# Root of the third norm on VectorE, builds and copies of the first chunk moved within the tile loop, and a wait cut in two

### Which function is being tuned?

```python
x = x + attention0(layernorm(x))            # 2 x 1024 tokens of 128 features
x = x + experts(layernorm(x))               # 8 experts, the best 2 of each token
x = x + attention1(layernorm(x))            # the third norm is this one
x = x + dense(layernorm(x))

def layernorm(x, eps=1e-05):
    return (x - mean(x)) / sqrt(var(x) + eps)

def attention1(h):                          # 16 heads, 16 features for q and k, 64 for v
    q, k, v = h @ Wq.T, h @ Wk.T, h @ Wv.T
    A = tril(taylor_exp(q) . taylor_exp(k)) # 1 + s + s*s/2 of the scaled score s
    y = A . v
    y = y * rsqrt(mean(y * y) + 1e-05) * g_weight
    return y @ Wo.T
```

### What was edited?

The reciprocal root of the third norm's first two chunks is taken on VectorE, by a guess from the bits and three Newton steps, chunk by chunk, and no longer by ScalarE's Ln and Exp for both at once. Additions, statistics, normalisation and turning of chunk 0 are placed at other steps of the loop; builds 0 and 1 are made at steps 15 and 16 and not 19 and 20. Their twelve first copies are issued by SyncE's queue two at a time behind the stores of tiles 40 to 45; before, nine followed the store of tile 43 and three were issued by ScalarE. ScalarE loads the table for Exp once, behind the loop. In pair 1 TensorE waits for the copies of builds 0 and 1 ahead of item 0 and for those of builds 2 and 3 ahead of item 4; before, for all four ahead of item 0.

```diff
+    def vector_rstd(self, dve, c, chained):
+        nc, b = self.nc, self.b
+        s = slice(TPC * c, TPC * (c + 1))
+        dve.wait_ge(self.moments, TPC * (c + 1))
+        value, guess, square = (b["root"][:, n, :] for n in range(3))
+        bits = lambda ap: ap.bitcast(I32)
+        chained(dve, nc.vector.tensor_scalar(value, b["mv"][:, s, 1], LN_EPS, None, ALU.add))
+        chained(dve, nc.vector.tensor_scalar(bits(square), bits(value), 1, None, ALU.arith_shift_right))
+        chained(dve, nc.vector.tensor_scalar(bits(guess), bits(square), -1.0, float(ROOT_BITS), ALU.mult, ALU.add))
+        for n in range(3):
+            chained(dve, nc.vector.tensor_tensor(square, guess, guess, ALU.mult))
+            chained(dve, nc.vector.scalar_tensor_tensor(out=square, in0=square, scalar=-0.5, in1=value,
+                                                             op0=ALU.mult, op1=ALU.mult))
+            if n < 2:
+                chained(dve, nc.vector.scalar_tensor_tensor(out=guess, in0=square, scalar=1.5, in1=guess,
+                                                                 op0=ALU.add, op1=ALU.mult))
+        nc.vector.scalar_tensor_tensor(out=b["rstd"][:, s], in0=square, scalar=1.5, in1=guess,
+                                       op0=ALU.add, op1=ALU.mult).then_inc(self.rstd, 1)
...
-    KEY_PART = 3
-
-    def first_copies(self, queue):
-
-        queue.wait_ge(self.s_lo, 1)
-        self.copy_group(queue, 0, 0, self.s_group[0])
-        queue.wait_ge(self.s_lo, 2)
-        self.copy_group(queue, 1, 0, self.s_group[0], range(self.KEY_PART))
-
-    def first_key_copies(self, queue):
-
-        queue.wait_ge(self.s_lo, 2)
-        self.copy_group(queue, 1, 0, self.s_group[0], range(self.KEY_PART, len(PRODUCTS1)))
+    STEP = 2
+
+    def first_copies(self, queue, step):
+
+        m, k = divmod(self.STEP * step, len(PRODUCTS1))
+        queue.wait_ge(self.s_lo, m + 1)
+        self.copy_group(queue, m, 0, self.s_group[0], range(k, k + self.STEP))
...
-    COPY_AFTER = 2 * SLOT_TILES - 3
+    COPY_AFTER = SLOT_TILES + 17
...
-    ADDS = {6: 0, 7: 1, 8: 2, 9: 3, 11: 4, 12: 5, 14: 6, 15: 7}
-    STATISTICS, RSTD, NORMALISE, TURN = {10: 0, 15: 1}, 16, {17: 0, 18: 1}, {18: 0, 19: 1}
-    BUILD = {19: 0, 20: 1, 21: 2, 22: 3}
+    ADDS = {6: 0, 8: 1, 9: 2, 10: 3, 13: 4, 14: 5, 15: 6, 16: 7}
+    STATISTICS, ROOTS, NORMALISE, TURN = {11: 0, 17: 1}, {12: 0, 18: 1}, {13: 0, 19: 1}, {14: 0, 20: 1}
+    BUILD = {15: 0, 16: 1, 21: 2, 22: 3}
...
-            if n == COPY_AFTER:
-                operands.first_copies(sp)
+            if n >= COPY_AFTER:
+                operands.first_copies(sp, n - COPY_AFTER)
...
-                if s == RSTD:
-                    nc.scalar.preload_act_table_set(LN_EXP)
-                    next_norm.scalar_rstd_several(act, 0, 2)
-                    router.scalar_exp(act, 1)
...
-        operands.first_key_copies(act)
         operands.scalar_middle(act, 3)
+        nc.scalar.preload_act_table_set(LN_EXP)
+        router.scalar_exp(act, 1)
...
+                if s in ROOTS:
+                    next_norm.vector_rstd(dve, ROOTS[s], router.chained)
...
-            if g == 1:
-                for m in range(operands.FIRST):
-                    operands.wait_copied(pe, m)
-            elif g and g % GROUP_PAIRS == 0:
+            if g > 1 and g % GROUP_PAIRS == 0:
...
+                if g == 1 and i in (0, LAST[0]):
+                    for m in range(2):
+                        operands.wait_copied(pe, 2 * (i // LAST[0]) + m)
...
-        nc.scalar.preload_act_table_set(LN_EXP)
         for g in range(2 * PAIRS):
```

More of the change, by code:

```diff
@@ L31 @@
 LN_EPS = 1e-5
+ROOT_BITS = 0x5f3759df
 BELOW = -3.0e38
@@ L82, in __init__ @@
         self.normed, self.turned, self.done, self.low = sem("normed"), sem("turned"), sem("xnT"), sem("low")
-        self.late = None
+        self.late, self.logged = None, 0
     def row(self, t):
@@ L126, in scalar_rstd @@
         nc.scalar.activation(b["logv"][:, s], b["mv"][:, s, 1], ACT.Ln, bias=b["eps"][:, 0:1]).then_inc(self.logv, 1)
-        act.wait_ge(self.logv, c + 1)
+        self.logged += 1
+        act.wait_ge(self.logv, self.logged)
         nc.scalar.activation(b["rstd"][:, s], b["logv"][:, s], ACT.Exp, scale=-0.5).then_inc(self.rstd, 1)
@@ L135, in scalar_rstd_several @@
         nc.scalar.activation(b["logv"][:, s], b["mv"][:, s, 1], ACT.Ln, bias=b["eps"][:, 0:1]).then_inc(self.logv, n)
-        act.wait_ge(self.logv, c + n)
+        self.logged += n
+        act.wait_ge(self.logv, self.logged)
         nc.scalar.activation(b["rstd"][:, s], b["logv"][:, s], ACT.Exp, scale=-0.5).then_inc(self.rstd, n)
+    def vector_rstd(self, dve, c, chained):
[16 more added lines that the diff above has]
+                                       op0=ALU.add, op1=ALU.mult).then_inc(self.rstd, 1)
     def vector_copy(self, dve, c, banks):
@@ L578, in build @@
             "rstd": sb("rstd", [P, TILES]), "eps": sb("eps", [P, 1]), "ident": sb("ident", [P, P]),
-            "one": sb("one", [P, 1]),
+            "one": sb("one", [P, 1]), "root": sb("root", [P, 3, TPC]),
         }
```

### What did one profiled run look like?

How to read it: one execution, slowest core, us unless ns; L and a number is a source line. 1 busy time by engine, 2 the same in 40 slices (tenths; PEclk the granted TensorE clock), 3 DMA queues, 4 the chain that set the end, 5 groups by cost and what they waited for, 6 DMA issues and landing times.

```text
span 868.5 us, 15736 instructions
## 1 busy us (share of the span) xinstructions
PE 802.1 (92%) x5578; PEld 311.3 (36%) x5578; DVE 667.0 (77%) x1121; ACT 580.2 (67%) x1031; POOL 297.4 (34%) x337
## 2 busy tenths in 40 slices
PE   5799999999999999979998859999999998999897
PEld 2122222232222223336655312233225532322496
DVE  5999999989999998545466649877885589778543
ACT  4059999989989998844436437767774486577522
POOL 2014033503000221637061636645643265335300
PEclk9569999999999999989999869999999999999999
DMA  2301313300224000032431565500320064000001
GB/s 61 43 2 26 56 39 65 54 2 17 30 89 141 3 2 2 23 98 81 112 83 31 110 89 72 74 2 5 87 55 1 1 86 61 1 1 1 0 2 49
DMA packets 44557, 38.15 MB, mean 44 GB/s; under 512 B 6208, under 2 KB 43008, under 8 KB 44416
## 3 DMA queue, kind: packets, MB, share of 16 engines
q1 hardware_dynamic: 41784, 32.38, 18.5%
q0 software_dynamic: 2048, 4.20, 1.9%
q10 hardware_dynamic: 648, 0.56, 0.5%
HBM read 14.50 MB, written 9.18 MB: 27 GB/s over the span
## 4 chain that ended last, share of the span: by engine, by line
PE 32%; DVE 7%; issue 5%; POOL 3%; ACT 3%; SPq 3%; DMA 2%; ACTq 0%; DVEq 0%; POOLq 0%
PE bank L1795 10%; PE pair L1777 5%; PE bank L1816 3%; SPq L499 3%; PE pair L1474 3%; ACT probs L1871 2%; PE pair L2060 2%; PE bank L1808 2%; PE bank L556 2%; DVE probs L1944 2%; POOL tokens L393 2%; PE bank L1490 1%; PE bank L2074 1%; DVE probs L1939 1%; DMA first_arena<-early 1%
## 5 line engine op out<-in xcount | busy, mean ns | idle before, releaser
L1160 DVE TENSOR_REDUCE tops<-pair 128x1 f32<-128x1024 f32 x256 | 295.9, 1218 | 17.4 <-PE pair L839 14.6
L1055 ACT ACTIVATE probs<-bank 128x512 f32<-128x512 f32 x512 | 275.8, 596 | 34.2 <-PE bank L862 29.7
L1871 ACT ACTIVATE probs<-pair 128x1024 f32<-128x1024 f32 x192 | 151.9, 807 | 84.3 <-PE pair L1777 81.8
L871 PE MATMUL bank<-probs,v_op 128*32 128x256 f32 x2048 | 164.7, 394 | 5.1 <-ACT work L1068 5.1
L839 PE MATMUL pair<-k_op,first_arena 56*128 56x512 bf16 x480 | 149.2, 393 | 4.6 <-DVE tops L1160 2.7
L862 PE MATMUL bank<-first_arena,k_op 59*128 59x512 bf16 x480 | 148.1, 382 | 0.0
L1944 DVE TENSOR_SCALAR probs<-probs 128x1024 f32<-128x1024 f32 (+3 forms) x160 | 113.3, 716 | 22.7 <-ACT probs L1871 22.3
L1795 PE MATMUL bank<-probs,xnT 128*64 128x512 f32 (+3 forms) x512 | 118.4, 541 | 2.0 <-DVE probs L1944 1.8
L1939 DVE SCALAR_TENSOR_TENSOR probs<-probs,tri 128x256 f32<-128x256 f32 x128 | 76.9, 601 | 39.3 <-ACT probs L1871 38.1
L1707 POOL TENSOR_TENSOR square_sb<-work 128x512 f32<-128x512 f32 x32 | 37.5, 1173 | 136.8 <-ACT work L1880 136.7
L871 PEld LDWEIGHTS bank<-probs,v_op 128*32 128x32 f32 x2048 | 40.5, 108 | 110.2 <-ACT probs L1055 72.2
(11 more groups left out here) (214 smaller groups left out, 1022.0 us busy)
## 6 DMA issues: line engine op xcount, KB each, us to landing
second_arena<-parts SPq DMA_DIRECT2D x48, 128.0 KB, 4.2
first_arena<-parts SPq DMA_DIRECT2D x36, 96.0 KB, 3.3
first_arena<-parts SPq DMA_DIRECT2D x49, 64.0 KB
sorted_y<-work SPq DMA_DIRECT2D x46, 64.0 KB, 1.5
first_arena<-early SPq DMA_DIRECT2D x12, 96.0 KB, 7.1
first_arena<-parts SPq DMA_DIRECT2D x33, 32.0 KB, 2.0
x<-x_in SPq DMA_DIRECT2D x4, 256.0 KB, 3.2
gate_up_sb<-gate_w SPq DMA_DIRECT2D x8, 128.0 KB, 4.3
```

Of the source, the lines that this page charges most:

```text
L871: mm = nc.tensor.matmul(banks[2][32 * h:32 * h + 32, cols], v_op[:, tile, :], probs[:, 2 * (kt % 2) + h // 2, h % 2, cols], start=(kt == 0 ...
L1055: nc.scalar.activation(probs[:, 2 * (kt % 2) + h // 2, h % 2, :], bank[:, :], ACT.Exp, scale=SCALE0 / COPIES0).then_inc(s_exp, 1)
L1160: nc.vector.tensor_reduce(tops[:, u, t, h:h + 1], pair_banks[turn % 2][:, :, :], axis=AX.XY, op=ALU.max).then_inc(s_red, 1)
L1871: nc.scalar.activation(probs[:, i % 4, :, q0:CH], pair_banks[i % 2][:, :, q0:CH], ACT.Square, bias=1.0, scale=0.25).then_inc(s_square, 1)
```

### What were the times without the change?

| | |
|---|---|
| time, median of 3 runs | 871.93 us (869.85 to 872.57) |
| the profiled execution | 870.27 us |
| its span in the trace | 868.5 us |
| PE (TensorE) busy | 802.1 us, 92% |
| DVE (VectorE) busy | 667.0 us, 77% |
| ACT (ScalarE) busy | 580.2 us, 67% |
| POOL (GpSimd) busy | 297.4 us, 34% |
| chain that ended last, SPq L499 (issue of operand copies) | 3% of the span |

### Did it help?

New time over old: 0.9908, so faster.

The changed kernel takes 863.14 us (median of 5 runs, 861.07 to 865.0) against 871.93 us before (median of 5 in the same session, 868.62 to 872.57). The ratio is 0.9908, with a 95% interval from 0.988 to 0.9937: 8.8 us sooner by the medians. The profiled execution of after has a span of 859.3 us against 868.5 us, 9.2 us less.

What follows compares the result with a forecast made beforehand. The prediction took SyncE's queue of 36 copies, up to the last landing, as the bound; that landing about 1.5 us sooner and the split wait start pair 1's fifth score some 9.5 us sooner, giving 862.3 us, range 858.5 to 867.0.

Steps and rivals of the forecast that it cites:

- The end of this stretch set by the copies of the one queue: After the last tile result, SyncE's queue issues 36 operand copies, 0.64 us each; pair 1's first scores wait for the last landing.
- The run of 36 copies 1 to 3 us sooner, and with it the last landing 1.5 us sooner: On SyncE's queue, first copies go two by two behind six stores; the 36 start earlier, the last lands near 512 us.
- Two Newton chains of 3.1 us each: VectorE in the tile loop: 12 dependent operations a chain at 0.26 us; loop ends 1 us sooner to 3 us later.
- The fifth score of pair 1 at 512 us, set by the last copy: On TensorE, scores 0 to 3 run while the last twelve copies land; the fifth starts about 512 instead of 521.76 us.
- 9.5 us carried to the end: The fifth score's gain of some 9.5 us, which TensorE, busy over 90% afterwards, keeps to the kernel's end.
- The other outcome named, 876 us: Chains add all 6.3 us to the loop, and middle copies land so late that the split wait earns nothing.

### Why was the prediction right?

The forecast was 862.3 us, in a range of 858.5 to 867.0; measured were 863.14 us. The main cause is the wait of pair 1 cut in two. The kernel before let TensorE idle 8.84 us ahead of pair 1's first scores for the landing of 36 copies, though the first four of these scores read only what the first 24 had brought. With this cut alone, and everything else as before, the kernel took 862.51 us against 870.59 us for the kernel before beside it, ratio 0.9906 (0.9883 to 0.9928); the full change has 0.9908 (0.988 to 0.9937). With everything but the cut it took 868.25 us, ratio 0.9976.

The steps, one by one:

- **The end of this stretch set by the copies of the one queue: right for the kernel before; but it was their landing, not their issue.** With the joint wait kept, pair 1 still stood 5.16 us for the last copy, and the whole kernel moved by what that landing moved: 2.9 us in the wait's end, 2.9 us in the span. The forecast counted the copies by their issue, 0.64 us each. In the kernel before the last issue was done at 506.0 us, but the time from issue to landing had grown to a median of 5.2 us for the middle twelve copies and 7.1 us for the last twelve, and the last landed at 513.2 us. The share of the DMA engines was 0.90 from 490 to 500 us and 1.13 from 500 to 510 (a sum of the packets' times, which can pass 1). So the transfers lagged behind the issue.
- **The run of 36 copies 1 to 3 us sooner, and with it the last landing 1.5 us sooner: the start a little too much, the landing too little.** The run started at 481.81 us against 482.71, 0.90 us sooner, and its last issue ended 0.4 us later than before; yet the last copy landed at 510.1 us against 513.2, 3.1 us sooner. In the traces this goes with the gathers of the second batch, which use the same DMA engines and wait for the last stores; in the kernel before the last two stores stood behind nine copies. Start of the first gather, and time from the last copy's issue to its landing: cut alone 485.24 and 7.5 us, roots on ScalarE 484.67 and 6.5, kernel before 484.60 and 7.8, joint wait kept 482.99 and 5.2, full change 482.45 and 4.3. That the earlier gathers are the reason is not shown; no run moved them alone.
- **Two Newton chains of 3.1 us each (6.2 us in all; the forecast wrote 6.3), the loop ending 1 us later: close.** The steps follow each other at 0.20 us and not at 0.26; the chains took 2.5 and 3.25 us, the second with one operation of 1.08 us that took 0.17 us in the first. The loop ended 0.34 us later. With the roots on ScalarE at the same steps it ended 3.2 us later than with the chains.
- **The fifth score of pair 1 at 512 us, set by the last copy: the time right, the limiter wrong.** It started at 511.30 us, but without any wait: the last copy had landed 1.2 us sooner. TensorE reached it from 505.14 us through its own work, 6.16 us against 8.20 us before. The granted clock was 1.00 in this stretch; before it was 0.72 on average, behind the 8.84 us of idle time at a clock of 0.50; so 2.04 of the 10.46 us won at the fifth score are the clock given back. That the two limits lay so close together is partly luck. Only with the cut on the old schedule was there a stop ahead of this score, 1.90 us until 513.68.
- **9.5 us carried to the end: a little too much.** 10.46 us were won at the fifth score. Then TensorE stood 2.98 us for VectorE's operation on the scores, which was late because its additions of gathered rows took 1.3 us each instead of 0.36 (see the last section), and 7.3 us were left at the ninth score. Up to 546 us the kernel before then lost 1.7 us in four short waits that the changed kernel did not have at these places, so that 9.1 us were left at the first scores of the other arena, and were kept to the last ones.
- **The other outcome named, 876 us, with the loop longer by the full 6.3 us and the middle twelve copies too late: it did not come.** The loop ended 0.34 us later, and the first score of pair 1 waited for no copy.

What stays open is whether the rest of the change pays anything once the wait is cut. In the profiles the first scores of the other arena start at 563.6 us with the full change and at 565.9 us with the cut alone, 2.3 us apart, as are the last ones (799.5 and 801.8 us). These are not the 2.38 us by which the fifth score started sooner with the full change: at the ninth score 0.21 us of them were left (520.09 against 520.30 us). The rest came later, where with the cut alone TensorE stood 0.65 and 0.81 us for VectorE and then ran at a granted clock of 0.50 from 536.2 to 539.6 us, and the full change had neither. The spans, moreover, differ by 0.8 us only (859.3 and 860.1 us) and the medians by 0.6 us the other way. The profiles show where the 1.5 us went: in the 14.2 us behind those last scores TensorE's granted clock was 0.88 of full speed with the full change and 1.00 with the cut alone. The windows view, full change, columns: stretch, length, busy us with the count of instructions for TensorE, its weight loads, VectorE, ScalarE and GpSimd, then granted clock, DMA share, GB/s.

```profile
799.50:813.70 14.20, 10.85 (x44) 6.28 (x43) 6.10 (x12) 6.58 (x10) 3.80 (x3) 0.88 0.00 1
```

The same view, the wait cut alone:

```profile
801.80:816.00 14.20, 10.84 (x49) 6.03 (x48) 6.73 (x12) 7.05 (x11) 3.79 (x3) 1.00 0.00 1
```

In both TensorE idles 3.33 us and then does the same 36 matrix products of the dense layer, in 10.64 us with the full change and in 9.17 us with the cut alone. The kernel before and the other two have 0.88 in this stretch. These are single executions; whether the cut alone keeps the clock there in all of them was not tried.

### What carries over to other kernels?

When an engine waits for a row of transfers, ask which of them its next instructions read, and wait for the others where they are first read: a wait cut in two was here worth the whole gain, for a few changed lines. Ask too whether the row ends with its last issue or, as here, some 7 us later with its last landing. Before shortening a queue or rebuilding what feeds it, test the wait alone; the larger rework of the loop was worth 2.1 us by itself and nothing that the timed runs could show on top. The small function on ScalarE that needed another table cost more in its two loads (1.28 us each) than in its work (0.5 us), and where VectorE had idle time, a dozen chained operations at 0.2 us were the cheaper way by the traces.

### What did the runs show of the hardware?

Some of VectorE's instructions took two to six times as long while GpSimd's tensor operations ran. In the full change's profile the second chain's shift of four integers in each partition took 1.08 us, until 466.90 us; the same operation took 0.17 us in the first chain. GpSimd's subtraction began 0.10 us ahead of it and ended at 466.88 us. The timeline of GpSimd there:

```profile
465.72 1.16 POOL L514 TENSOR_TENSOR parts<-work,parts 128x512 bf16<-128x512 f32 x1 [0.34 <-ACT parts L510]
```

At 513.71 us two additions took 2.59 us together; at 518.01 us, with GpSimd idle, two of the same took 0.72 us. The timeline of VectorE:

```profile
513.71 2.59 DVE L423 SCALAR_TENSOR_TENSOR x<-tokens,gates,x 128x128 f32<-128x128 f32 x2
516.34 1.41 DVE L1959 TENSOR_SCALAR probs<-probs 128x1024 f32<-128x1024 f32 x1
...
518.01 0.72 DVE L423 SCALAR_TENSOR_TENSOR x<-tokens,gates,x 128x128 f32<-128x128 f32 x2
518.77 0.69 DVE L1959 TENSOR_SCALAR probs<-probs 128x1024 f32<-128x1024 f32 x1
```

and of GpSimd:

```profile
513.73 1.27 POOL L1729 TENSOR_TENSOR y_parts<-square_sb,y_parts 128x512 fp32r<-128x512 f32 x1
514.95 1.20 POOL L514 TENSOR_TENSOR parts<-work,parts 128x512 bf16<-128x512 f32 x1
516.12 1.08 POOL L1723 TENSOR_TENSOR square_sb<-work 128x512 f32<-128x512 f32 x1
519.71 1.63 POOL L1727 TENSOR_SCALAR y_parts<-square_sb 128x512 fp32r<-128x512 f32 x1 [2.51 <-PE bank L1824]
```

The Trainium skill, page "SBUF — State Buffer", section "Who interferes with whom", says that GpSimd shares a pair of memory ports with VectorE, that the pair is locked for a whole instruction, and that VectorE instructions with two inputs in SBUF, or in a mode that uses both ports, are the ones that contend for it. These rows agree: the additions have two such inputs, and the shift was held until 0.02 us after GpSimd's end. The shift has one input, so by this rule it must have run in such a mode, which no row shows. Not every row agrees: an operation with two such inputs, in the same trace, took no longer than usual in the middle of a GpSimd operation (times on GpSimd are rough):

```profile
512.10 1.55 POOL L1727 TENSOR_SCALAR y_parts<-square_sb 128x512 fp32r<-128x512 f32 x1
512.81 0.41 DVE L1954 SCALAR_TENSOR_TENSOR probs<-probs,tri 128x256 f32<-128x256 f32 x1
```

No run here moved one of these operations to prove it.
